# Inverse roots of two routed groups in one POOL call, rings of six output tiles, and a new order of the routed stage

### What is the reference?

```python
shared_out = silu(h @ sw1.T) @ sw2.T
top_idx, top_prob = argmax(probs), max(probs)          # one of 8 experts a token
routed_out = top_prob * (silu(h @ ew1[top_idx].T) @ ew2[top_idx].T)
x = layernorm(x + shared_out + routed_out)             # (y - mean) / sqrt(var + eps)
```

### What does the change do?

The mean and variance, the root and the bias of two consecutive groups lie side by side in one tile (`gmv2`, `grs2`, `gnb2`, rings of two pairs). `gpower` and `gnb_` run once for a pair, on 128x4 numbers, when the second group's variances are there. The ring of output tiles has 6 entries, the ring of row numbers 12. In all engine loops the order and the shifts are new, and the rows of padding are written eight iterations later relative to the loads.

```diff
--- before.py
+++ after.py
@@ -38,7 +38,7 @@
 LN_EPS = 1e-5
 NU = 4
 NX2 = 5
-NGR, NGB, NGS, NGY, NGI = 5, 4, 3, 4, 8
+NGR, NGB, NGS, NGY, NGI = 5, 4, 3, 6, 12
 RNE = 12582912.0
 NEG = -1e30
 BANK = 512
@@ -54,7 +54,7 @@
     "qklo": 1, "max": NT, "rinv": NT, "x1": NT, "T1l": DC, "x2": 2, "x2p": 1, "TTl": DC,
     "qks": NT, "chw": 4, "Ml": 1, "x3": NT, "HTl": 2, "Sl": FC, "y": NT, "r": 2, "rg": 1, "rout": 7, "acc": 2, "rank": 1, "place": 3, "hid": 1,
     "rs3": 1, "rsum": 1,
-    "gTr": 1, "gT": 1, "gTl": 1, "gnb": 1, "gup": FC, "gsilu": FC, "gSh": 1, "gSl": 1, "gdown": NGT, "gy": NGT, "gx": NGT,
+    "gTr": 1, "gT": 1, "gTl": 1, "gup": FC, "gsilu": FC, "gSh": 1, "gSl": 1, "gdown": NGT, "gy": NGT, "gx": NGT,
     "gn": NGT,
 }
 
@@ -163,7 +163,10 @@
     R3 = ring("R3", 2, [P, 2, NT])
     SQ2 = ring("SQ2", 2, [P, NT])
     SQ3 = ring("SQ3", 2, [P, NT])
-    gnb4 = ring("gnb4", 4, [P, NGT])
+
+    gmv2 = ring("gmv2", 2, [P, 2 * NGT, 2])
+    grs2 = ring("grs2", 2, [P, 2 * NGT])
+    gnb2 = ring("gnb2", 2, [P, 2 * NGT])
     SUMS = ring("SUMS", 2, [P, DC])
     R1 = sb("R1", [RED, 1])
     CHW = sb("CHW", [P, DC])
@@ -295,10 +298,10 @@
 
 
     names = (
-        "X0 X1 XT wall small tiny zero hrec0 hrec1 rrec0 rrec1 e0n e1n gath0 gath1 gath2 gath3 gath4 gatr0 gatr1 gatr2 gatr3 gatr4 hpads rpads gid out0 out1 out2 out3 "
+        "X0 X1 XT wall small tiny zero hrec0 hrec1 rrec0 rrec1 e0n e1n gath0 gath1 gath2 gath3 gath4 gatr0 gatr1 gatr2 gatr3 gatr4 hpads rpads gid out0 out1 out2 out3 out4 out5 "
         "const pset vset rest w0sum w0T W0T m0 m1 eround0 eround1 et0 et1 ET0 ET1 dgm e2s guard smaxT sbound "
         "ode nb gn1 gn2 nb2 osum gnr oexp oexp2 "
-        "bn0 bng mv0 mvg ve0 ve1 ve2 veg rs1 rs2 rsg csum bias padrow wqk bqk w0l "
+        "bn0 bng mv0 mvg ve0 ve1 ve2 veg rs1 rs2 rsg gnb2 csum bias padrow wqk bqk w0l "
         "counts sort "
     ).split() + list(PER)
     s = {n: ctx.enter_context(nc.semaphore(n)) for n in names}
@@ -492,9 +495,9 @@
                 sp.dma_start(rrec[bass.DynSlice(o + k * P, P), :], rpad[:]).then_inc(s["rpads"], 16)
 
         row_of = {}
-        for w in range(47):
+        for w in range(49):
+            pads(w - 9)
             gload(w - 3)
-            pads(w - 1)
             rload(w - 7)
         sp.wait_ge(s["small"], NSMALL)
         for w in range(NG - NGY, NG):
@@ -1263,12 +1266,12 @@
             last.then_inc(s["gdown"], 1)
 
         pe.wait_ge(s["sort"], NSORT)
-        for w in range(47):
-            gTr(w)
-            gup(w - 3, 1)
-            gup(w - 2, 0)
-            gdown(w - 4, 0)
-            gdown(w - 4, 1)
+        for w in range(49):
+            gTr(w - 4)
+            gup(w - 6, 0)
+            gup(w - 6, 1)
+            gdown(w - 8, 0)
+            gdown(w - 8, 1)
 
 
 
@@ -1875,21 +1878,22 @@
         def gn(w, j):
             if not 0 <= w < NG:
                 return
-            act.wait_ge(s["gnb"], at("gnb", w))
+            q, o = w // 2, w % 2 * NGT + j
+            act.wait_ge(s["gnb2"], q + 1)
             yj = G_y[w % NGY][:, j, :]
-            act.activation(yj, yj, ACT.Identity, bias=gnb4[w % 4][:, j:j + 1], scale=rstd[w % 4][:, j:j + 1]).then_inc(s["gn"], 1)
+            act.activation(yj, yj, ACT.Identity, bias=gnb2[q % 2][:, o:o + 1], scale=grs2[q % 2][:, o:o + 1]).then_inc(s["gn"], 1)
 
         act.wait_ge(s["sort"], NSORT)
         act.wait_ge(s["hT"], at("hT", B - 1, 1))
         act.wait_ge(s["hrec0"], 8 * NT * B)
         act.wait_ge(s["hrec1"], 8 * NT * B)
-        for w in range(47):
-            gSh(w - 4)
-            gsilu(w - 3, 0)
-            gn(w - 7, 1)
-            gT(w)
-            gsilu(w - 3, 1)
-            gn(w - 6, 0)
+        for w in range(49):
+            gSh(w - 5)
+            gn(w - 9, 0)
+            gsilu(w - 4, 0)
+            gn(w - 9, 1)
+            gsilu(w - 4, 1)
+            gT(w - 1)
 
 
     def dve_program():
@@ -3332,21 +3336,28 @@
             if not 0 <= w < NG:
                 return
             dve.wait_ge(s["bng"], NGT * w + j + 1)
-            dve.bn_aggr(mv[w % 4][:, j, :], bst[w % 4][:, j, :]).then_inc(s["mvg"], 1)
+            if w >= 4:
+                dve.wait_ge(s["gnb2"], w // 2 - 1)
+            dve.bn_aggr(gmv2[w // 2 % 2][:, w % 2 * NGT + j, :], bst[w % 4][:, j, :]).then_inc(s["mvg"], 1)
 
         def gve(w):
             if not 0 <= w < NG:
                 return
+            q, o = w // 2, slice(w % 2 * NGT, (w % 2 + 1) * NGT)
             dve.wait_ge(s["mvg"], NGT * (w + 1))
             if w >= 4:
+                dve.wait_ge(s["gn"], at("gn", 2 * q - 3, NGT - 1))
+            dve.tensor_tensor(grs2[q % 2][:, o], gmv2[q % 2][:, o, 1], G_r[w % NGR][:, :, D + 1], ALU.add).then_inc(s["veg"], 1)
+
+        def gnb_(w):
+
+            if not 0 <= w < NG or w % 2 == 0:
+                return
+            q = w // 2
+            dve.wait_ge(s["rsg"], q + 1)
+            if q >= 2:
                 dve.wait_ge(s["gn"], at("gn", w - 4, NGT - 1))
-            dve.tensor_tensor(rstd[w % 4][:, 0:NGT], mv[w % 4][:, 0:NGT, 1], G_r[w % NGR][:, :, D + 1], ALU.add).then_inc(s["veg"], 1)
-
-        def gnb_(w):
-            if not 0 <= w < NG:
-                return
-            dve.wait_ge(s["rsg"], w + 1)
-            dve.scalar_tensor_tensor(gnb4[w % 4][:], mv[w % 4][:, 0:NGT, 0], -1.0, rstd[w % 4][:, 0:NGT], ALU.mult, ALU.mult).then_inc(s["gnb"], 1)
+            dve.scalar_tensor_tensor(gnb2[q % 2][:], gmv2[q % 2][:, :, 0], -1.0, grs2[q % 2][:], ALU.mult, ALU.mult).then_inc(s["gnb2"], 1)
 
         def gTl(w):
             if not 0 <= w < NG:
@@ -3363,19 +3374,19 @@
             dve.wait_ge(s["gSh"], at("gSh", w))
             dve.scalar_tensor_tensor(G_Sl[w % NGB][:], G_S[w % NGS][:], sdn[:, 1:2], G_Sh[w % NGB][:], ALU.mult, ALU.subtract).then_inc(s["gSl"], 1)
 
-        for w in range(47):
-            gx(w - 7, 1)
-            gbn(w - 7, 0)
-            gbn(w - 7, 1)
-            gmv(w - 7, 0)
-            gTl(w - 2)
-            gmv(w - 7, 1)
-            gy(w - 6, 0)
-            gve(w - 7)
-            gSl(w - 5)
-            gy(w - 6, 1)
-            gnb_(w - 7)
-            gx(w - 6, 0)
+        for w in range(49):
+            gmv(w - 6, 1)
+            gy(w - 5, 0)
+            gve(w - 6)
+            gTl(w - 1)
+            gy(w - 5, 1)
+            gSl(w - 4)
+            gnb_(w - 6)
+            gx(w - 5, 0)
+            gx(w - 5, 1)
+            gbn(w - 5, 0)
+            gbn(w - 5, 1)
+            gmv(w - 5, 0)
 
 
     def pool_program():
@@ -3542,11 +3553,12 @@
             pool.tensor_copy(Gid[w % NGI][:], G_h[w % NGR][:, :, D].bitcast(I32)).then_inc(s["gid"], 1)
 
         def gpower(w):
-            if not 0 <= w < NG:
+
+            if not 0 <= w < NG or w % 2 == 0:
                 return
             pool.wait_ge(s["veg"], w + 1)
-            r_ = rstd[w % 4][:, 0:NGT]
-            pool.tensor_tensor(r_, r_, mhalf[:, 0:NGT], ALU.pow).then_inc(s["rsg"], 1)
+            r_ = grs2[w // 2 % 2][:]
+            pool.tensor_tensor(r_, r_, mhalf[:, 0:2 * NGT], ALU.pow).then_inc(s["rsg"], 1)
 
         def scatter(w, j):
             if not 0 <= w < NG:
@@ -3556,11 +3568,11 @@
             pool.indirect_dma_start(t["out"], bass.IndirectOffsetOnAxis(Gid[w % NGI][:, j:j + 1], 0),
                                     G_y[w % NGY][:, j, :], None, bounds_check=TOK - 1, oob_is_err=False).then_inc(s[f"out{w % NGY}"], 16)
 
-        for w in range(47):
-            scatter(w - 6, 0)
-            gpower(w - 5)
-            scatter(w - 6, 1)
-            gid_(w - 2)
+        for w in range(49):
+            gpower(w - 7)
+            scatter(w - 9, 0)
+            scatter(w - 9, 1)
+            gid_(w)
 
     NCONST, NREST, NSORT = 7, 50, 10
     sp_program()
```

### Where does the old version spend its time?

How to read it: one execution, slowest core, us unless ns; L and a number is a source line. 1 busy time by engine, 2 the same in 40 slices (tenths; PEclk the granted TensorE clock), 3 DMA queues, 4 the chain that set the end, 5 groups by cost and what they waited for, 6 DMA issues and landing times. The chain is left out here.

```text
span 863.0 us, 18264 instructions
## 1 busy us (share of the span) xinstructions
PE 764.6 (89%) x5453; PEld 607.5 (70%) x5453; DVE 714.2 (83%) x2164; ACT 675.4 (78%) x1451; POOL 366.1 (42%) x384
## 2 busy tenths in 40 slices
PE   3789999999999999999999999998567888888883
PEld 1468778777787787877788788876335677777772
DVE  4877788888888898888888889886655889999996
ACT  2457669878887996987897799785655899999994
POOL 2000010142433523324233353254352578888888
PEclk8779999999999999999999999999688999999997
DMA  7031210211302222122130220111027955555441
GB/s 257 18 98 50 74 51 26 81 66 50 132 26 75 74 85 88 51 98 75 56 117 26 75 99 16 59 45 62 26 80 216 234 178 157 176 161 179 136 126 48
DMA packets 50976, 80.77 MB, mean 94 GB/s; under 512 B 8954, under 2 KB 27838, under 8 KB 50880
## 3 DMA queue, kind: packets, MB, share of 16 engines
q1 hardware_dynamic: 39392, 52.69, 20.9%
q0 software_dynamic: 9984, 25.29, 8.3%
q10 hardware_dynamic: 1504, 1.64, 0.6%
HBM read 49.57 MB, written 32.11 MB: 95 GB/s over the span
## 5 line engine op out<-in xcount | busy, mean ns | idle before, releaser
L3388 POOL TENSOR_TENSOR R<-rstd,mhalf 128x4 f32<-128x4 f32 x16 | 20.0, 1251 | 283.1 <-DVE rstd L1921 283.1
L3556 POOL DMA_INDIRECT out<-G_y,Gid x80 | 88.6, 1108 | 20.0 <-issue 14.1
L1261 PE MATMUL bank<-E2T,G_Sh 128*128 (+1 forms) x320 | 73.0, 275 | 22.5 <-DVE G_Sl L3364 22.4
L561 PE MATMUL bank<-X,PT 128*128 128x257 f32 x320 | 82.8, 396 | 1.2 <-DVE X L1965 0.5
L3431 POOL DMA_INDIRECT rrec<-R,pos x64 | 68.1, 1064 | 33.3 <-issue 23.1
L1863 ACT ACTIVATE G_S<-bank,e1b,e1s 128x256 f32<-128x256 f32 x160 | 81.2, 562 | 0.8 <-PE bank L1249 0.6
L1249 PE MATMUL bank<-G_T,E1T 128*128 128x256 f16 x640 | 79.2, 276 | 1.0 <-issue 0.8
L3422 POOL DMA_INDIRECT hrec<-HN,pos x64 | 65.3, 1020 | 27.7 <-issue 15.9
L3549 POOL TENSOR_TENSOR rstd<-rstd,mhalf 128x2 f32<-128x2 f32 x40 | 63.8, 1594 | 23.6 <-DVE rstd L3343 16.6
L1261 PE MATMUL bank<-E2T,G_Sl 128*128 (+1 forms) x320 | 73.1, 275 | 0.0
L1249 PEld LDWEIGHTS bank<-G_T,E1T 128*128 (+1 forms) x640 | 62.3, 99 | 11.0 <-issue 3.4
(11 more groups left out here) (370 smaller groups left out, 2503.5 us busy)
## 6 DMA issues: line engine op xcount, KB each, us to landing
G_r<-rrec SPq DMA_DIRECT2D x40, 258.0 KB
G_h<-hrec SPq DMA_DIRECT2D x40, 257.0 KB
XT<-in_xT SPq DMA_DIRECT2D x16, 512.0 KB
X<-in_x SPq DMA_DIRECT2D x16, 512.0 KB, 6.0
e1n<-in_ew SPq DMA_DIRECT2D x8, 512.0 KB
e2n<-in_ew SPq DMA_DIRECT2D x8, 512.0 KB, 3.8
rrec<-rpad SPq DMA_DIRECT2D x18, 129.0 KB, 7.2
hrec<-hpad SPq DMA_DIRECT2D x18, 128.5 KB, 7.1
```

The source lines that it names most:

```text
L561: last = pe.matmul(bk[:, 0:D + 1], PT[b % 2][:, o:o + P], X[b % 2][:, k, :], start=k == 0, stop=k == i)
L1261: last = pe.matmul(banks[j][:, 0:D], x[w % NGB][:, f, j * P:(j + 1) * P], E2T[:, expert_of[w], f, :], start=k == 0, stop=k == 2 * FC - 1)
L3556: pool.indirect_dma_start(t["out"], bass.IndirectOffsetOnAxis(Gid[w % NGI][:, j:j + 1], 0), G_y[w % NGY][:, j, :], None, bounds_check=TOK ...
```

### What were the times without the change?

| what | value |
|---|---|
| time, median of 3 (lowest to highest) | 866.41 us (863.96 to 866.41) |
| the profiled execution's own time | 864.33 us |
| its span | 863.0 us |
| busy over the span: PE, DVE, ACT, POOL | 764.6, 714.2, 675.4, 366.1 us |
| busy from 740 to 780 us: PE, DVE, ACT, POOL | 34.95, 38.17, 39.37, 34.62 us of 40 |
| granted TensorE clock from 740 to 780 us | 1.00 |
| from one group to the next between 740 and 758 us | 4.75 us |
| DVE between 740 and 758 us: `gTl`, one `gy`, `gSl` of a group | 0.84, 0.48, 1.28 us |
| inverse roots of the routed groups | 40 calls, mean 1594 ns |

### What happened to the run time?

Slower: a run takes 1.4% more time than it did.

The changed kernel takes 876.4 us (median of 8, 874.9 to 878.7) where the kernel before took 863.9 us on the same chip (median of 8, 862.4 to 866.4): a ratio of 1.014, 95% interval 1.012 to 1.016. It is slower by 12.5 us; a gain of 8 us had been forecast.

What follows compares the result with a forecast made beforehand. POOL was taken to bound the routed stage, then ACT: 36 groups times 0.21 us is 7.6 us off, start about 1.5 us off, end about 1 us lost; 866.4 less 8, predicted 858.5 us, between 852 and 865.

Steps and rivals of the forecast that it cites:

- POOL closes the loop, and the root costs it 1.70 us: Routed stage: POOL's scatter, root, DVE's bias and ACT's normalisation set the 4.75 us period; the root takes 1.70 us of it.
- ACT becomes the bound, at 4.54 us a group: Routed stage: with POOL near 4.0 us, ACT limits, at 4.75 us less 0.21 us of waiting for the late root.
- DVE, 0.3 us a group freer, lies below that: Routed stage: DVE, with half the bias calls and 0.3 us a group freer, stays below ACT's 4.54 us.
- It makes one root for two groups, which gives POOL 0.6 to 1.05 us a group: Routed stage: one 128x4 root of 1.3 to 2.2 us replaces 3.4 us of roots for two groups on POOL.
- The start and the end: Routed stage: start gains about 1.5 us from padding writes leaving the first loads; end loses about 1 us to a longer root.
- The way to the other side: Slower case, chance 0.06 for slower: the pair's root lands in the low-half pass, delays bias and DVE; about 875 us.

### Why was the prediction wrong?

**Main cause.** The new order of DVE's calls puts the read of the expert index (a register load at the head of the first gate multiplication, `gy`, of a group) right behind two variance calls, of which the second waits for DVE's own statistics call. In the group looked at, the multiplication started 0.84 us after the read did, and DVE stood idle for 0.68 us of that. In each of the groups 1 to 31 the idle time was 0.64 to 1.03 us, 23.2 us in all against 4.2 us before. PE, POOL and ACT wait for DVE, so a group takes 5.29 us in place of 4.75. It is shown from both sides. With that read alone moved to behind the low-half pass (`gSl`) in DVE's loop, the changed kernel took 854.7 us, ratio 0.987 to the kernel before. And the kernel before, with only the transposed low half (`gTl`) moved away from between the two variance calls, so that the read lost its cover, took 875.8 us, ratio 1.013.

**"POOL closes the loop, and the root costs it 1.70 us"** was right as far as the runs show. In every kernel with the transposed low half between the variance sum and the bias, POOL waits for DVE ahead of the root, for 0.4 to 2.5 us each time between 700 and 820 us, and DVE's wait for the root, 5.9 us over the 26 bias calls of that stretch in the kernel before, is gone.

**"ACT becomes the bound, at 4.54 us a group"** was right for the changed kernel with the read moved: there ACT was busy for 40.00 of 40 us and a group took 4.50 to 4.60 us in turns, 4.58 in the mean, or 0.17 us less than before where 0.21 had been forecast. DVE, at 39.34 us, was close behind. In the changed kernel as it stands ACT waits for DVE (35.02 us busy of 40).

**"DVE, 0.3 us a group freer, lies below that"** is the step that failed. DVE's cost was taken from the sum of its instructions in the old order, less its wait for the root. The profile's busy time does not count register loads, and an order changes what they hide behind. The diff shows the new place of the read, and the trace of the kernel before had its durations: 0.31 us for the load and 0.19 us for the register operations, under a transposed low half of 0.84 us. The idle time measured in the changed kernel, 23.2 us over 31 groups or 0.75 us a group, on top of the 4.5 us that DVE was busy a group (34.32 of 40 us at 5.29 us a group), gives 5.25 us, close to the 5.29 us measured. The forecast had no such term.

**"It makes one root for two groups, which gives POOL 0.6 to 1.05 us a group"**: was a little low, and the credit went to the wrong part. The pair took 1.05 us and not the 1.3 to 2.2 us assumed, which makes 1.18 us a group; for the 2.2 us the forecast named no row. But the new order alone brought the single root from 1.70 to 0.73 us: it now stands beside the transposed low half and not beside the low-half pass. In the changed kernel with the pairing undone and the read moved, the ratio to the kernel before was 0.990, against 0.987 with the pair and the read moved.

**The start and the end.** The forecast gained 1.5 us at the start of the routed stage and lost 1 us at its end. In the changed kernel with the read moved, the first twelve groups took 54.1 us against 61.0 us, of which 12 times 0.17 us is the steady pace: about 5 us came from stalls at the start. How much of that is the later padding writes was not tried. In the changed kernel as it stands the exposed read ate it (61.8 us). The end, from the last low-half pass on, cost 2.2 us more and not 1.

**The way to the other side** that was named, a root that runs past the bias, did not come: in the changed kernel the root ended 1.15 us before the bias began. The time given for that case, 875 us, is near the measured one by chance.

### What carries over to other kernels?

In these profiles a register load on an engine's own queue has no busy time. When calls are reordered, ask for each such load which work covers it and what the call just ahead of it waits for. Here it cost 0.75 us a group behind a call with a late wait, at the head of its user, and almost nothing (1.3 us of idle time in all) behind the longest pass, whose wait was over early; there it ran 1.2 us before that pass began. If groups with a constant in place of the load run faster in the same loop, suspect the load. And when every engine waits and the busiest one idles ahead of one line, look at the chain with the sequencers in it before believing the releaser that the waits name.

### What was not expected of the hardware?

- A wait stopped the run-ahead. DVE's sequencer started the register load when the wait of the instruction ahead of it was over, and no earlier: in the changed kernel at 748.99 us, against the end of the statistics call at 748.95 us, for which the variance call waits. In the kernel before it was 745.24 us against 745.19 us, though there the variance call itself started only at 745.95 us. The Trainium skill, "Advanced Engine Details and Errata", section "Sequencer and Instruction Queues", says that other engine instructions can be read and queued while a control instruction executes; that could not help here, as the instruction behind the load uses its result, and the engine stood idle for 0.68 us. No run here shows an instruction behind a load run under it.
- The root of 128x2 took 1.70 us when it started 0.17 us after the low-half pass (1.28 us, two SBUF inputs), and ended 0.59 us after that pass did; beside the transposed low half, which reads one input from PSUM, it took 0.73 us. The scatter that now stands beside the low-half pass took 1.99 us, where the longer one of the kernel before took 1.25 us. The Trainium skill, "SBUF — State Buffer", section "Who interferes with whom", says that a DVE instruction with two SBUF inputs contends with a GpSimd instruction that reads SBUF, that the contention is an exclusive lock, and that a DVE instruction with at most one SBUF input, outside the modes with two ports, does not contend. By that rule the root's two lengths are what is to be expected, and the traces agree.
